# A one-core graph layer: another order of loads in the opening, one ring for turned pairs, one plain pair less

**Profiler page.** How to read it: one execution, slowest core, us unless ns; L and a number is a source line. 1 busy time by engine, 2 the same in 40 slices (tenths; PEclk the granted TensorE clock), 3 DMA queues, 4 the chain that set the end, 5 groups by cost and what they waited for, 6 DMA issues and landing times.

```text
span 807.2 us, 8482 instructions
## 1 busy us (share of the span) xinstructions
PE 772.2 (96%) x2880; PEld 539.3 (67%) x2880; DVE 721.6 (89%) x782; ACT 436.6 (54%) x496; POOL 729.9 (90%) x353
## 2 busy tenths in 40 slices
PE   2789999999999999999999999999999999999997
PEld 0456766676767767776776676766776767776675
DVE  4689999999899988989898999899998989899894
ACT  3447767665554554545554555555555465455553
POOL 2579899799998999989999999989989999999996
PEclk9699999999999999999999999999999999999999
DMA  9999999999999999999999999999999999999970
GB/s 270 346 362 363 351 364 364 331 363 364 368 374 375 377 376 373 374 370 373 367 372 374 375 373 373 368 370 369 368 373 371 373 368 374 364 366 374 371 266 13
DMA packets 151595, 285.77 MB, mean 354 GB/s; under 512 B 6144, under 2 KB 16384, under 8 KB 151552
## 3 DMA queue, kind: packets, MB, share of 16 engines
q1 hardware_dynamic: 75776, 142.62, 50.9%
q10 hardware_dynamic: 75776, 142.62, 50.8%
HBM read 281.02 MB, written 4.19 MB: 353 GB/s over the span
## 4 chain that ended last, share of the span: by engine, by line
DMA 39%; DVE 24%; PE 20%; issue 7%; POOL 5%; ACTq 3%; ACT 2%; DVEq 0%; POOLq 0%
DMA adj_sb<-in_adj_dram 35%; DVE raw_t L442 11%; DVE plain_t L442 5%; PE acc L508 5%; POOL a_lo L277 5%; PE acc L517 5%; PE acc L531 5%; PE acc L522 5%; DMA h_plain<-in_x_dram 3%; DVE a_lo L450 3%; ACT a_hi L329 2%; ACTq L180 2%; DVE turned L442 1%; DVE back L457 1%; DVE acc_sb L462 1%
## 5 line engine op out<-in xcount | busy, mean ns | idle before, releaser
L277 POOL TENSOR_TENSOR a_lo<-raw_t,a_hi 128x1024 fp32r<-128x1024 f32 x304 | 720.6, 2411 | 56.7 <-ACT a_hi L329 55.9
L329 ACT CAST a_hi<-raw_t 128x1024 fp32r<-128x1024 f32 x304 | 316.3, 1050 | 275.8 <-DVE raw_t L442 240.9
L442 DVE STREAM_TRANSPOSE raw_t<-adj_sb 128x1024 f32<-128x1024 f32 x304 | 362.1, 1216 | 5.3 <-PE acc L531 3.7
L517 PE MATMUL acc<-a_hi,h_hi 128*128 128x512 f32 x768 | 266.0, 428 | 11.2 <-ACT a_hi L329 11.0
L531 PE MATMUL acc<-a_lo,h_hi 128*128 128x512 f32 x768 | 264.7, 426 | 0.0
L508 PE MATMUL acc<-plain_t,h_plain 128*128 128x512 f32 x512 | 245.7, 603 | 11.9 <-DVE plain_t L442 11.9
L522 PE MATMUL acc<-a_hi,h_lo 128*128 128x512 f32 x768 | 240.9, 395 | 6.6 <-DVE h_lo L412 6.6
L442 DVE STREAM_TRANSPOSE plain_t<-adj_sb 128x1024 f32<-128x1024 f32 x128 | 156.6, 1223 | 46.1 <-DMA adj_sb<-in_adj_dram 45.9
L517 PEld LDWEIGHTS acc<-a_hi,h_hi 128*128 128x128 f32 x768 | 142.4, 189 | 74.6 <-ACT a_hi L329 27.5
L531 PEld LDWEIGHTS acc<-a_lo,h_hi 128*128 128x128 f32 x768 | 145.1, 189 | 58.2 <-issue 28.7
L522 PEld LDWEIGHTS acc<-a_hi,h_lo 128*128 128x128 f32 x768 | 144.6, 189 | 42.0 <-DVE h_lo L412 9.3
(11 more groups left out here) (22 smaller groups left out, 46.6 us busy)
## 6 DMA issues: line engine op xcount, KB each, us to landing
adj_sb<-in_adj_dram SPq DMA_DIRECT2D x126, 1024.0 KB, 16.6
adj_sb<-in_adj_dram ACTq DMA_DIRECT2D x126, 1024.0 KB, 20.5
x_res<-in_x_dram SPq DMA_DIRECT2D x16, 128.0 KB, 11.5
h_res<-in_L_gnn_h_dram SPq DMA_DIRECT2D x16, 128.0 KB, 11.8
x_res<-in_x_dram ACTq DMA_DIRECT2D x16, 128.0 KB, 10.8
h_res<-in_L_gnn_h_dram ACTq DMA_DIRECT2D x16, 128.0 KB, 13.0
out_dram<-acc_sb SPq DMA_DIRECT2D x16, 128.0 KB, 11.9
out_dram<-acc_sb ACTq DMA_DIRECT2D x16, 128.0 KB, 15.8
```

The source lines that it names most:

```text
L277: nc.gpsimd.tensor_tensor(a_lo[:, i % RAW_RING, :, :], raw_t[:, i % RAW_RING, :, :], a_hi[:, i % HIGH_RING, :, :].bitcast(fp32), ALU.subtr ...
L329: nc.scalar.copy(a_hi[:, i % HIGH_RING, :, :], raw).then_inc(a_hi_ready, 1)
L442: nc.vector.transpose(to.rearrange("p t (j r) -> p t j r", r=QUAD), blocks).then_inc(pair_turned, 1)
L517: nc.tensor.matmul(acc[:, u % ACC_RING, :], h_hi[:, k, i, :], a_hi[:, slot, i, :], start=(k == 0 and i == 0), stop=False)
```

**Starting point.**

- median of 3 runs: 816.02 us (811.62 to 819.94)
- profiled execution, its own time: 809.0 us, span 807.2 us
- TensorE matmul busy: 772.2 us (96%)
- GpSimd busy: 729.9 us (90%)
- VectorE busy: 721.6 us (89%)
- ScalarE busy: 436.6 us (54%)
- DMA: 285.77 MB, mean 354 GB/s
- low part of a pair on GpSimd (L277): 304 times, mean 2411 ns
- low part of a pair on VectorE (L450): 80 times, mean 1193 ns
- one turned pair on VectorE (L442): 512 times, mean 1216 to 1237 ns

**Computes.**

```python
def reference(x, adj, L0_gnn_h):            # x (8192, 128), adj (8192, 8192), float32
    h = maximum(layernorm(x, axis=-1, eps=1e-05), 0.0)
    return x + 0.9 * (adj @ h) + 0.1 * L0_gnn_h
```

**Change tried.**

- All four groups of x (8 pairs each, before: six groups of 2, 2, 4, 8, 8, 8) are loaded behind the first half of adj's first window and ahead of its second half and of the windows after it. The statistics of the first 8 pairs stand before the first turned pair, those of pairs 8 to 23 at place 3 and those of 24 to 31 at places 4 to 11. Scale and shift of all pairs have room of their own.
- Turned pairs of kinds P and G share one ring of seven, indexed by place; before there were a ring of two for P and one of six for split pairs. a_lo of a D pair takes its slot of that ring.
- TensorE multiplies the identity 36 times into a PSUM tile ahead of its first pair.
- The first window of a chunk has the kinds P, G, G, D, G, G, D, G in place of P, G, G, D, G, P, G, G: 7 plain pairs of 32 in place of 8, G stays at 19, D goes from 5 to 6.
- The very last pair is of kind D; the last window is loaded in two halves.
- The output has a tile of its own, so that copying the next chunk's sums doesn't wait for the store.

```diff
--- before.py
+++ after.py
@@ -34,20 +34,20 @@
     LOADED = 16 * NQ
 
     ADJ_RING = 3
-    PLAIN_RING = 2
-    RAW_RING = 6
+    TURNED_RING = 7
     HIGH_RING = 4
     ACC_RING = 4
     LOW_LAG = 3
     VECTOR_LAG = 2
-
-    PIECE = [range(0, 2), range(2, 4), range(4, 8)]
-
-
-    KINDS = ("PGGDGPGG" "PGGDGPGG" "PGGDGPDG" "PGGDGPGG")
+    WARM = 36
+
+    PIECE = [range(0, 4), range(4, 8)]
+
+
+    KINDS = ("PGGDGGDG" "PGGDGPGG" "PGGDGPDG" "PGGDGPGG")
     SPLIT_K = [k for k in range(CPAIRS) if KINDS[k] != "P"]
     PLAIN_K = [k for k in range(CPAIRS) if KINDS[k] == "P"]
-    assert KINDS[-1] == "G" and len(KINDS) == CPAIRS
+    assert KINDS[-1] != "P" and len(KINDS) == CPAIRS
 
 
 
@@ -56,18 +56,18 @@
               (2, 3), (4, 2), (5, 0), (3, 3), (5, 1), (5, 2), (4, 3), (6, 0),
               (6, 1), (5, 3), (6, 2), (7, 0), (6, 3), (7, 1), (7, 2), (7, 3)]
     WINDOW += [(u, w) for u in range(8, CHUNKS) for w in range(WINDOWS)]
+    LAST = len(WINDOW) - 1
 
     ORDER = [(v, g) for v in range(len(WINDOW)) for g in range(PAIRS)]
     CHUNK_OF = [WINDOW[v][0] for v, _ in ORDER]
     K_OF = [WINDOW[v][1] * PAIRS + g for v, g in ORDER]
     PLACES = len(ORDER)
-    KIND = [KINDS[k] for k in K_OF]
+
+    KIND = [KINDS[k] for k in K_OF[:-1]] + ["D"]
     SPLITS = [s for s in range(PLACES) if KIND[s] != "P"]
-    PLAINS = [s for s in range(PLACES) if KIND[s] == "P"]
     POOLS = [s for s in range(PLACES) if KIND[s] == "G"]
     VECTORS = [s for s in range(PLACES) if KIND[s] == "D"]
     NTH_SPLIT = {s: i for i, s in enumerate(SPLITS)}
-    NTH_PLAIN = {s: i for i, s in enumerate(PLAINS)}
     NTH_POOL = {s: i for i, s in enumerate(POOLS)}
     NTH_VECTOR = {s: i for i, s in enumerate(VECTORS)}
     FIRST = {u: min(s for s in range(PLACES) if CHUNK_OF[s] == u) for u in range(CHUNKS)}
@@ -75,17 +75,16 @@
 
 
 
-    GROUP = [range(0, 2), range(2, 4), range(4, 8), range(8, 16), range(16, 24), range(24, 32)]
-    MOMENTS_AT = [None, None, 0, 9, 26, 48]
-    H_AT = [0, 2, 4, 19, 37, 59]
-    H_STEP = [1, 1, 1, 2, 2, 2]
+
+    GROUP = [range(w * PAIRS, (w + 1) * PAIRS) for w in range(WINDOWS)]
     GROUPS = len(GROUP)
-    GROUP_OF = {k: lg for lg in range(GROUPS) for k in GROUP[lg]}
-    MOST = 2 * max(len(group) for group in GROUP)
-    MOMENTS_PLACE = {k: MOMENTS_AT[lg] + k - GROUP[lg][0] for k, lg in GROUP_OF.items() if lg > 1}
-    ROOT_PLACE = [None, 0] + [MOMENTS_PLACE[GROUP[lg][-1]] + 1 for lg in range(2, GROUPS)]
-    H_PLACE = {k: H_AT[lg] + H_STEP[lg] * (k - GROUP[lg][0]) for k, lg in GROUP_OF.items()}
-    X_AFTER_WINDOW = {1: 3, 3: 4, 5: 5}
+    MOST = 2 * PAIRS
+    MOMENTS_PLACE = {k: 3 if k < 24 else k - 20 for k in range(PAIRS, CPAIRS)}
+    GATHER_PLACE = {k: 3 if k < 24 else k - 19 for k in range(PAIRS - 1, CPAIRS)}
+    ROOT_PLACE = [None, 4, 4, 13]
+    RECIP_PLACE = [None, 3, 3, 12]
+    H_PLACE = {k: max(k - 2, 0) if k < PAIRS else {1: 10, 2: 28, 3: 46}[k // PAIRS] + 2 * (k % PAIRS)
+               for k in range(CPAIRS)}
 
 
     COPY_AFTER, BACK_AFTER, SUM_AFTER, WRITE_AFTER, STORE_AFTER = 5, 7, 11, 13, 14
@@ -110,11 +109,10 @@
             return ctx.enter_context(nc.semaphore(name))
 
         adj_sb = sb("adj_sb", [P, ADJ_RING, BLOCKS, W])
-        plain_t = sb("plain_t", [P, PLAIN_RING, 2, CHUNK])
-
-        raw_at = -(-nc.sbuf_base // 32) * 32
-        raw_t = sb("raw_t", [P, RAW_RING, 2, CHUNK])
-        a_lo = nc.alloc_sbuf_tensor_at("a_lo", [P, RAW_RING, 2, CHUNK], fp32r, offset=raw_at)
+
+        turned_at = -(-nc.sbuf_base // 32) * 32
+        turned_t = sb("turned_t", [P, TURNED_RING, 2, CHUNK])
+        a_lo = nc.alloc_sbuf_tensor_at("a_lo", [P, TURNED_RING, 2, CHUNK], fp32r, offset=turned_at)
         a_hi = sb("a_hi", [P, HIGH_RING, 2, CHUNK], fp32r)
 
         h_at = -(-nc.sbuf_base // 32) * 32
@@ -124,6 +122,7 @@
         acc_sb = sb("acc_sb", [P, CHUNK])
         x_res = sb("x_res", [P, CHUNK])
         h_res = sb("h_res", [P, CHUNK])
+        out_sb = sb("out_sb", [P, CHUNK])
         ident = sb("ident", [P, P])
         eps = sb("eps", [P, 1])
         first_root = sb("first_root", [P, 1])
@@ -134,22 +133,20 @@
         var_eps = sb("var_eps", [P, MOST])
         minus_mean = sb("minus_mean", [P, MOST])
         newton = sb("newton", [P, MOST])
-        rstd = sb("rstd", [P, 2, MOST])
-        shift = sb("shift", [P, 2, MOST])
+        rstd = sb("rstd", [P, 2 * CPAIRS])
+        shift = sb("shift", [P, 2 * CPAIRS])
 
         acc = ps("acc", [P, ACC_RING, CHUNK])
-        turned = ps("turned", [P, 2, CHUNK])
+        turned_ps = ps("turned_ps", [P, 2, CHUNK])
 
         back = ps("back", [P, 2, CHUNK])
 
-
-        out_sb = acc_sb
-
-        first_piece_loaded = [sem(f"first_piece_loaded{b}") for b in range(len(PIECE))]
+        piece_loaded = {v: [sem(f"piece_loaded{v}_{b}") for b in range(len(PIECE))] for v in (0, LAST)}
         window_loaded = [sem(f"window_loaded{w}") for w in range(ADJ_RING)]
         x_loaded = [sem(f"x_loaded{lg}") for lg in range(GROUPS)]
         const_ready = sem("const_ready")
         ident_ready = sem("ident_ready")
+        array_warmed = sem("array_warmed")
         stats_ready = sem("stats_ready")
         moments_ready = sem("moments_ready")
         root_ready = sem("root_ready")
@@ -180,11 +177,12 @@
                 eng.dma_start(adj_sb[q * QUAD:(q + 1) * QUAD, v % ADJ_RING, :, :],
                               adj_v[u, q, w]).then_inc(window_loaded[v % ADJ_RING], 16)
 
-        def load_first_piece(eng, quadrants, b):
+        def load_piece(eng, quadrants, v, b):
+            u, w = WINDOW[v]
             a, e = 2 * QUAD * PIECE[b][0], 2 * QUAD * (PIECE[b][-1] + 1)
             for q in quadrants:
-                eng.dma_start(adj_sb[q * QUAD:(q + 1) * QUAD, 0, :, a:e],
-                              adj_v[0, q, 0, :, :, a:e]).then_inc(first_piece_loaded[b], 16)
+                eng.dma_start(adj_sb[q * QUAD:(q + 1) * QUAD, v % ADJ_RING, :, a:e],
+                              adj_v[u, q, w, :, :, a:e]).then_inc(piece_loaded[v][b], 16)
 
         def load_x(eng, quadrants, lg):
             a, b = GROUP[lg][0], GROUP[lg][-1] + 1
@@ -201,9 +199,6 @@
             else:
                 eng.wait_ge(low_by_pool, NTH_POOL[s] + 1)
 
-        def tiles_of(lg):
-            return 2 * len(GROUP[lg])
-
 
 
         def store(eng, quadrants, u):
@@ -221,21 +216,21 @@
         def _(sp):
             half = (0, 1)
             load_x(sp, half, 0)
-            load_first_piece(sp, half, 0)
-            load_x(sp, half, 1)
-            load_first_piece(sp, half, 1)
-            load_x(sp, half, 2)
-            load_first_piece(sp, half, 2)
-            load_window(sp, half, 1)
-            load_x(sp, half, X_AFTER_WINDOW[1])
-            load_window(sp, half, 2)
+            load_piece(sp, half, 0, 0)
+            for lg in range(1, GROUPS):
+                load_x(sp, half, lg)
+            load_piece(sp, half, 0, 1)
+            for v in range(1, ADJ_RING):
+                load_window(sp, half, v)
             for s in range(PLACES + STORE_AFTER + 1):
                 for v in range(ADJ_RING, len(WINDOW)):
                     if s == (v - ADJ_RING + 1) * PAIRS:
                         wait_window_free(sp, v)
-                        load_window(sp, half, v)
-                        if v in X_AFTER_WINDOW:
-                            load_x(sp, half, X_AFTER_WINDOW[v])
+                        if v < LAST:
+                            load_window(sp, half, v)
+                        else:
+                            for b in range(len(PIECE)):
+                                load_piece(sp, half, LAST, b)
                 for u in range(CHUNKS):
                     if s == END[u] + STORE_AFTER:
                         store(sp, half, u)
@@ -255,26 +250,24 @@
 
             def layernorm_scales(lg):
 
-                i, n = lg % 2, tiles_of(lg)
+                i, tiles = lg % 2, slice(lg * MOST, (lg + 1) * MOST)
                 if lg > 0:
                     pool.wait_ge(scales_ready, lg)
-                pool.wait_ge(moments_ready, GROUP[lg][-1] + 1)
-                nc.gpsimd.tensor_scalar(var_eps[:, :n], moments[:, i, :n, 1], EPS, 1.0, ALU.add, ALU.mult)
-                step(nc.gpsimd.tensor_scalar(minus_mean[:, :n], moments[:, i, :n, 0], -1.0, 0.0, ALU.mult, ALU.add))
+                pool.wait_ge(moments_ready, (lg + 1) * PAIRS)
+                nc.gpsimd.tensor_scalar(var_eps[:, :], moments[:, i, :, 1], EPS, 1.0, ALU.add, ALU.mult)
+                step(nc.gpsimd.tensor_scalar(minus_mean[:, :], moments[:, i, :, 0], -1.0, 0.0, ALU.mult, ALU.add))
                 pool.wait_ge(recip_ready, lg + 1)
-                step(nc.gpsimd.tensor_tensor(newton[:, :n], recip[:, i, :n], recip[:, i, :n], ALU.mult))
-                step(nc.gpsimd.tensor_tensor(newton[:, :n], newton[:, :n], var_eps[:, :n], ALU.mult))
-                step(nc.gpsimd.tensor_scalar(newton[:, :n], newton[:, :n], -0.5, 1.5, ALU.mult, ALU.add))
-                if lg >= 2:
```

(139 more changed lines are left out.)

**Forecast.** The prediction took TensorE as the bound in the middle of the run, with the loads almost level. It summed 816 - 5.3 - 2 + 1 to about 810 us, with 801 to 819 us in 8 of 10 cases.

**Outcome.** The edit cost 0.74% of the run time.

The changed kernel took 816.62 us (median of 20 runs, 813.51 to 822.08), the kernel before 811.13 us beside it (20 runs, 807.22 to 819.94): ratio 1.0074, 95% interval 1.0055 to 1.0093. Ratios here leave disturbed runs out and so need not equal the quotient of the medians. So the two profiles lie further apart than the medians.

The account below looks back on a forecast made before the run.

Parts of the forecast that it names:

- the start of the sum: Whole kernel: the 816 us from which the forecast took off 5.3 and 2 us and added 1 us.
- the floor that the loads set: Tail: halving the last window and giving VectorE the last low part would lower the loads' limit by some 5 us.
- the 5.3 us booked for the plain pair less: All 16 chunks: one plain pair less in each saves TensorE 0.33 us, 5.3 us in all.
- The failed step: Tail: loading the last window in halves helps lower the loads' limit by some 5 us, keeping most of 5.3 us.
- TensorE sets the pace; a plain pair less takes off 5.3 us.: Middle: TensorE is the bound, loads almost level; one plain pair less in each of 16 chunks saves 5.3 us.
- The opening is even.: Opening: the warm-up's saving of some 2 us and the idling behind sixteen pairs of statistics were counted as even.
- The block of statistics that I feared: Opening: statistics of sixteen pairs hold turned pairs back 8 us more than is won back; time 822 us, no own chance.
- that of the warm-up: Opening: TensorE ran at half clock in 20 to 30 us, busy 6.7 us; warm-up can save some 2 us.
- The last low part on VectorE shortens the tail.: Tail: last low part takes 1.2 us against 2.4 us; with the halves, the loads' limit falls some 5 us.
- the shorter ring: Ring of seven: shortens VectorE's lead by about one pair, which takes a little back; no separate size given.

**Why the prediction was wrong.**

I forecast 810 us, within 801 to 819, starting from a median of 816 us over three runs, and thus a gain of 0.7%. Over twenty runs the kernel before takes 811.13 us and the changed one 816.62 us: 0.7% slower. That 816.62 us lies within the forecast range is luck: the start of the sum was 5 us too high, and the change went the other way.

**The main cause is the last window in halves.** The forecast gave the split a gain and no cost: the floor that the loads set would fall by some 5 us, so that most of the 5.3 us booked for the plain pair less could be kept. The split costs 7 to 10 us. With the last window loaded whole and all the rest of the change kept, the kernel took 808.40 us, ratio 0.9951 to before; with the split alone put into the kernel before it took 818.81 us, ratio 1.0094. The mechanism: ScalarE issues half of adj's transfers in its own stream of instructions. Its two transfers of the last window took 2.8 us to issue, the four of the split 10.8 us. For 9.9 us ScalarE rounded no pair; its consumers ran out of rounded pairs, TensorE idled 6.3 us and came back at half clock for 5.5 us (776.3 to 781.8 us), in a stretch with no slack left to make it up. The failed step counted when the data would be there, and put at nothing what it takes of ScalarE to ask for it in twice as many transfers, which are also twice as many packets. The page of before had a hint that I did not use: the chain of waits gave 3% to ScalarE's queue. That the stall is the cost, and not the slower arrival of small transfers, is shown by moving the split's transfers off ScalarE: ratio 0.9987 in place of 1.0074, although the last window then came at 228 GB/s.

Why four such issues take 10.8 us is argued and not shown. The same kernel issued two transfers of the same size in its opening, when little was in flight, in 1.03 us:

```profile
1.69 1.03 ACTq L184 DMA_DIRECT2D adj_sb<-in_adj_dram  x2
```

This fits issues that wait for room behind windows still in flight; no run varied that alone.

The Trainium skill, DMA: Bandwidth & Descriptors, section Issuing engines are not separate DMA queues, says that issuing from several engines saves only sequencer time, "which is usually small relative to the DMA itself". The traces here disagree in both: ScalarE was held 10.8 us to issue 2 MiB, while its transfers of 512 KB took a median of 12.9 us from issue to landing, and SyncE alone moved 228 GB/s where it and ScalarE together moved 354. The second comparison also changed how many quadrants were loaded at a time, so it doesn't show that the second queue by itself makes the difference.

**"TensorE sets the pace; a plain pair less takes off 5.3 us."** The price of a plain pair against a split one was read rightly, 1.72 against 1.39 us, but it bought nothing: with the last window whole, eight plain pairs took 807.15 us and seven 808.40 us. By the two intervals, an estimate, the term is 0 give or take some 3.5 us, and not 5.3 us. The traces don't settle who took it: from 200 to 600 us TensorE was over 99% busy with either, the loads were at 371 to 374 GB/s, and GpSimd, whose count of low parts the change leaves alone, was 95 to 96% busy. The forecast said that TensorE and the loads are nearly level, and then still booked nearly the whole saving.

**"The opening is even."** Roughly right. Turned pairs on VectorE, before (first fence) and changed (second): stretch, VectorE's busy time with the number of pairs, granted clock, DMA share, GB/s.

```profile
0.00:20.00 20.00, 4.74 (x4) 0.99 0.99 269
20.00:40.00 20.00, 8.81 (x8) 0.67 1.06 345
40.00:60.00 20.00, 12.31 (x11) 0.91 1.06 363
60.00:100.00 40.00, 29.85 (x25) 0.96 1.06 357
100.00:200.00 100.00, 77.32 (x67) 1.00 1.05 357
```

```profile
0.00:20.00 20.00, 4.01 (x4) 1.00 0.99 292
20.00:40.00 20.00, 4.54 (x4) 0.52 1.08 344
40.00:60.00 20.00, 10.96 (x10) 0.96 1.06 355
60.00:100.00 40.00, 30.96 (x28) 1.00 1.06 342
100.00:200.00 100.00, 80.13 (x68) 1.00 1.05 354
```

The changed kernel is 5 pairs behind at 60 us and 1 at 200 us. The block of statistics that I feared took 11.7 us for its sixteen pairs (20.7 to 32.4 us), but spreading it out brought nothing: VectorE waited 13.7 us for the load of the next pair instead, and the kernel was slower (ratio 1.0078 against 0.9951 with the block, both with the last window whole). The sum took 2 us off without saying for what; the only 2 us named is that of the warm-up, which the forecast had netted out by counting the opening as even. It did not come in the way forecast: the array was busy until 12.6 us, but in 20 to 40 us the granted clock was 0.52, near the lower of its two levels (0.50, 1.2 GHz), with TensorE busy for only 9.6 of those 20 us; before it was 0.67 there.

**"The last low part on VectorE shortens the tail."** Not seen: with the last window whole, 46.8 us pass from its issues to the end, before 46.6 us (one profile each).

What is left, the ratio 0.9951 of the change without its split, comes from the rest: loads of x, ring of seven, warm-up, output tile. These were not taken apart. One sign, in the view of waits (total us, times, longest us): VectorE's waits for adj from 100 to 760 us fell from 41.2 us before to

```profile
DVE turned_t L436 <- DMA adj_sb<-in_adj_dram: 13.2, 18, 1.9
```

in the changed kernel, but its waits for TensorE to free the ring rose from 3.4 to 20.1 us in turn, as the forecast expected of the shorter ring.

**What to carry over.**

A transfer issued by a compute engine is an instruction of that engine: before splitting a load, look at how long its queue rows last when windows are in flight, and at who waits for that engine's next result. If a load is to be split near the end, issue the pieces from an engine that computes nothing, or keep the number of transfers on the computing one; here neither beat the window loaded whole by both engines (0.9951). When several bounds lie close together, as TensorE, the loads and GpSimd do here, don't book a saving on one of them in full: a reckoned 5.3 us on TensorE brought nothing measurable.

**What the runs showed of the hardware.**

- The time of an issue is not a constant: from 600 us on, two transfers of 1 MiB took ScalarE 0.9 to 4.8 us to issue, four of 512 KB 10.8 and 10.9 us (two kernels). Two of 512 KB in the opening, with little in flight, took 1.03 us.
- SyncE's queue alone, one quadrant at a time, moved 228 GB/s; SyncE and ScalarE together, two quadrants at a time, 354 GB/s in the same stretch (770 to 780 us), with the DMA engines as busy (share 1.07 and 0.99).
- Halves issued by both engines moved at 285 to 330 GB/s in the changed kernel (slices of 1.5 us from 774.5 to 782 us) and at 318 to 363 in the kernel before with the split (slices of 2 us from 770 to 780 us); whole windows in the kernel before at 367 to 385 (770 to 777.5 us). What this costs by itself was not measured.
